# Coefficient spreading in a deformable convolution: four matmuls of 32 columns in place of one of 128

## The chip, the cores and the metric

The kernel runs on one core of a Trainium2 chip. The metric is device time in microseconds (us), the median of several runs. TensorE (PE in the rows) multiplies matrices into the banks of PSUM, VectorE (DVE), ScalarE (ACT) and GpSimd (POOL) work on elements, and SyncE (SP) issues nearly all transfers (DMA). The engines run side by side, each in its own order, and wait for one another through semaphores.

## The reference

Four convolution layers are applied one after the other to x of shape (8, 32, 128, 128), each on the group-normalised input and added to it. The change lies in the second, a deformable 3x3 convolution:

```python
x = x + _L1_conv_ref(_gn(x), L1_conv_w_off, L1_conv_b_off, L1_conv_w_def, L1_conv_b_def)

off = conv2d(x, w_off, b_off, pad=1, dil=1)
off = jnp.clip(off, -1.0, 1.0)
# for each of the 9 taps: py, px = pixel + tap + off; y0, x0 = floor; ly, lx = rest
samp = gather(y0, x0) * w00 + gather(y0, x0 + 1) * w01 + gather(y0 + 1, x0) * w10 + gather(y0 + 1, x0 + 1) * w11
out = jnp.einsum('bckhw,ock->bohw', samp, w_def) + b_def
```

Offsets lie within one pixel, so a sample is the pixel itself plus the differences to its neighbours times the positive and negative halves of the offsets.

## The kernel before

Eight images are worked on in two groups (`g`) of four. Per group the four layers follow one another on the resident array `X`. The deformable layer has two parts: an offset part (offset convolution, clipping, splitting every fp32 offset into three bf16 terms that go to DRAM) and the product part, the stage of the change. The product part runs over 16 tiles of 8 rows (`deform(i)`: the first tile apart, 15 in a hardware loop). A tile has four units (`b`, one image each) of six steps, 24 steps in all.

In each step three products of an image window and a coefficient are made, two on VectorE and one on GpSimd. For VectorE, TensorE first spreads the coefficient from its bf16 terms to all 128 partitions (`spread_coefs`, L1244): the selector `sel` times the stack `st[kind][e]`, once per half tile of 512 pixels, into one of three pairs of banks (`RING`). `kind` 0 uses all 108 rows of the stack; `kind` 1, the products of two offsets, has only 36. VectorE then takes the positive part from PSUM, multiplies it with the window (L1663) and writes one of eight buffers `A`. GpSimd (L845) reads coefficients that a transfer has already spread (`cf`, six buffers). TensorE sums the products with the convolution's weights (`sum_item`, L1270): 32 columns per matmul, so that two products times two halves fill four pieces of 32 columns side by side. The table `SUMMED` fixes how many sums follow the spreads of each step: four products, or two in every fourth step. When a unit is summed ScalarE copies it (L1006); once a tile four joining matmuls (L1280) and VectorE's adding (L1636) close it.

SyncE's queue goes in order, per unit: the first coefficients for GpSimd (L612), the images of the unit (L600, then eight pieces at L604) into one of two sets of buffers as soon as the unit two before it is summed, then five more coefficients, each when GpSimd has freed its buffer. Ahead of every second unit stand the bf16 stacks (L620). The stage's buffers lie in `arena`, where the offset part had its own: the stacks lie over its difference images, so the first loads of the stage wait until those are stored (`hold` is a wait on a semaphore).

The spreading matmul before:

```python
for h in range(HALVES):
    k_rows = VE_ROWS if kind else STKROWS
    last = nc.tensor.matmul(banks(2 * (n % RING) + h), sel[0:k_rows, tap, b % GP, :],
                            st[kind][e][0:k_rows, PX1 * h:PX1 * h + PX1], start=True, stop=True)
```

Of the kernel before, what the change touches and what calls it, by code (L numbers as in the profile page):

```python
# [4 lines left out]
B, C, H, W = 8, 32, 128, 128  # L5
HW = H * W
GB = 4
# [6 lines left out]
N0 = H // R0  # L14
PX0 = R0 * W
R1 = 4
PX1 = R1 * W
# [4 lines left out]
VE_ROWS = 3 * 2 * 2 * 3  # L22
# [5 lines left out]
RING = 3  # L28
# [7 lines left out]
GP = GB // 2  # L36
STKROWS = VE_ROWS + GP_ROWS
# [19 lines left out]
def build(nc, x, w1, b1, fscale, conv_bias, w_off, b_off, w_def, b_def, dw_w, dw_b, pw_w, pw_b, cv_w, cv_b,  # L57
# [23 lines left out]
    with ctx:  # L81
# [3 lines left out]
        def sem(name):  # L85
            return ctx.enter_context(nc.semaphore(name))
# [9 lines left out]
        sel = sb("sel", [P, TAPS, GP, P], bf16)  # L96
# [99 lines left out]
        q = [take(R0, W) for _ in range(2)]  # L196
# [21 lines left out]
        st = [[take(PX0 // 2).bitcast(bf16) for _ in range(GB // GP)] for _ in range(2)]  # L218
# [29 lines left out]
        def banks(b, n=1):  # L248
            return ps[:, b * BANK:(b + n) * BANK]
# [48 lines left out]
        imgs_stored = [sem(f"imgs_stored{u}") for u in range(2)]  # L298
        last_rows_stored = sem("last_rows_stored")
# [8 lines left out]
        stk_loaded = [sem(f"stk_loaded{e}") for e in range(GB // GP)]  # L308
        img_loaded = [sem(f"img_loaded{u}") for u in range(2)]
        spread = sem("spread")  # L310
        cf_loaded = [sem(f"cf_loaded{k}") for k in range(NCF)]
        halves_stored = [sem(f"halves_stored{u}") for u in range(2)]
        perms_turned = sem("perms_turned")
# [47 lines left out]
        IMG0 = 16 * 4  # L361
# [22 lines left out]
        for b in range(GB):  # L384
# [9 lines left out]
            for first, step, many, of_row in ((0, 2, 4, 0), (1, 4, 2, 4)):  # L394
                last = lo + first + step * 3 * many
# [109 lines left out]
        def hold(eng, semaphore, value):  # L505


            eng.wait_ge(semaphore, value)
            eng.sem_inc(phases_begun, 1)
# [5 lines left out]
        def _(sy):  # L515
# [25 lines left out]
            for g in range(NG):  # L541
# [73 lines left out]
                def load_splits(i, c, e):  # L615
                    hold(sy, spread, TILE_VE * c + UNIT_VE * GP * (e + 1))
                    for s, lo, many, step, src in ((0, 0, 6, 4, stk_d[e, ds(i, 1), 1, 0, 0, 0:PX0]),
                                                   (0, VE_ROWS, 12, 2, stk_d[e, ds(i, 1), 0, 0, 0, 0:PX0]),
                                                   (1, 0, 6, 1, stz_d[e, ds(i, 1), 0, 0, 0, 0:PX0])):
                        sy.dma_start(st[s][e][lo:lo + 3 * GP * many],  # L620
                                     placed(src, [[step * 3 * GP * PX0, many], [PX0, 3 * GP], [1, PX0]]))\
                          .then_inc(stk_loaded[e], 16)
# [3 lines left out]
                for i in range(N0 + 1):  # L626
                    if i + 2 < N0:
                        store_images(i + 2)
                    if i == N0 - 1:
                        for k, tile in ((2, E[1]), (3, F[1])):  # L630
                            n = LW if k == 2 else LW - 1
                            sy.dma_start(img_d[k, :, (H + 1) * LW:(H + 1) * LW + n], tile[:, R0 * LW:R0 * LW + n])\
                              .then_inc(last_rows_stored, 16)
                        hold(sy, last_rows_stored, 16 * 2 * (g + 1))
                        for u in range(2):
                            hold(sy, imgs_stored[u], IMG0 * (1 + N0 // 2 * (g + 1)))
                        hold(sy, off_conv, 2 + N0 * (g + 1))
                        for k in range(2):
                            hold(sy, stk_stored[k][0], STK0 * (1 + N0 // 2 * g + 2))
                        load_splits(0, g * N0, 0)  # L640
                        load_images(0, g * N0, 0)
                    if i:
                        store_halves(i - 1)
                    if i < N0:
                        store_splits(0, i)
                    if i:
                        store_splits(1, i - 1)
# [83 lines left out]
        def _(po):  # L731
# [69 lines left out]
            for g in range(NG):  # L801

                for i in range(N0):
                    u = i % 2
# [6 lines left out]
                for x in range(3):  # L811
                    po.memset(xq[x][:, :, 0:2], 0.0)
                    last = po.memset(xq[x][:, :, W + 2:LW], 0.0)
# [3 lines left out]
                for q in range(NQ):  # L817
                    flat = xq[q % 3].rearrange("p h w -> p (h w)")
                    po.wait_ge(xt1_ready, g * NQ + q + 1)
                    for u in range(2):  # L820
                        n = g * N0 + 2 * q + u
# [7 lines left out]
                        po.tensor_tensor(F[u][:, 0:EROWS * LW - 1], E[u][:, 1:EROWS * LW], E[u][:, 0:EROWS * LW - 1],  # L829
                                         ALU.subtract).then_inc(diffs_ready, 1)  # L830

                for u in range(2):
                    for k in range(2):
                        hold(po, stk_stored[k][u], STK0 * (1 + N0 // 2 * (g + 1)))
                with po.Fori(0, N0) as i:
                    c = g * N0 + i
                    for t in range(TILE_STEPS):
                        b, s = t // STEPS, t % STEPS
# [261 lines left out]
        def _(pe):  # L1100
# [66 lines left out]
            for g in range(NG):  # L1167
# [66 lines left out]
                def spread_coefs(c, t, k, n):  # L1234

                    b = t // STEPS
                    e = b // GP
                    _, kind, tap = step_products(t)[k]
                    if n % (GP * UNIT_VE) == 0:
                        pe.wait_ge(stk_loaded[e], 16 * 3 * (c + 1))  # L1240
                    pe.wait_ge(dve_prod, TILE_VE * c + n + 1)
                    for h in range(HALVES):
                        k_rows = VE_ROWS if kind else STKROWS
                        last = nc.tensor.matmul(banks(2 * (n % RING) + h), sel[0:k_rows, tap, b % GP, :],  # L1244
                                                st[kind][e][0:k_rows, PX1 * h:PX1 * h + PX1], start=True, stop=True)
                    last.then_inc(spread, 1)

                def sum_item(c, n):
# [559 lines left out]
```

## Time and profile before

| | us |
|---|---|
| median of 3 runs | 4043.98 (4027.56 to 4049.63) |
| the profiled execution, its own time | 4046.7 |
| its span, first to last instruction | 4044.9 |
| TensorE busy in the span | 3545.2 (88%) |
| VectorE busy | 3117.7 (77%) |
| GpSimd busy | 2182.2 (54%) |
| ScalarE busy | 712.0 (18%) |
| matmuls of the sums, L1270 | 1320.2, 10752 records |
| spreading matmuls, L1244 | 842.8, 3072 records |
| VectorE's products, L1663 | 1789.6, 1536 |

A matmul of fp32 leaves two records in the trace, one of bf16 leaves one. Busy time of TensorE is modelled, and matmuls overlap: a stretch that reads 100% may hold time in which the array takes in nothing, so starts in order of time tell more than busy shares. The clock in the rows is the share of 2.4 GHz that was granted.

### The profile page before, as it was taken

Reading aid. Unit: us, or ns where it says so; the run is one execution under the profiler, and the core shown is the slowest. Engines: PE = TensorE matmul, PEld = TensorE weight load, DVE = VectorE, ACT = ScalarE, POOL = GpSimd, SP = SyncE. Lnnn points to the kernel's source line nnn. Section 1 sums busy time; section 2 is a strip of 40 time slices with the busy share of each in tenths; the row PEclk is TensorE's granted clock in tenths of the full one; section 3 lists DMA queues with packets and bytes.
Section 4 is the critical chain, followed back from the end, with each engine's and each line's share of the span. In section 5 each row is a group of like instructions: output and inputs, shape, how many; then the busy total and the mean of one; then the engine's idle time right before and its main releaser. Section 6 shows DMA issues by size and latency. Waiting matters only on the chain. (4 is left out here: it accounts for less than half of the span.)

```text
span 4044.9 us, 73484 instructions
## 1 busy us (share of the span) xinstructions
PE 3545.2 (88%) x24988; PEld 1092.0 (27%) x25016; DVE 3117.7 (77%) x3139; ACT 712.0 (18%) x779; POOL 2182.2 (54%) x1159
## 2 busy tenths in 40 slices
PE   3865899999999968998777659999999999599969
PEld 2232122222222213443222212222222222144423
DVE  5868788888888866776466878888888888477754
ACT  1366000000000022112434630000000000211134
POOL 3373677877778752221015637787777778322200
PEclk8987999999999989999888879999999999799989
DMA  5877999999999962000887879999999999401016
GB/s 161 215 293 285 303 320 312 312 315 313 312 314 309 316 207 69 24 24 0 227 223 210 335 267 306 309 313 312 308 312 317 311 314 312 159 25 30 12 42 185
DMA packets 294443, 933.84 MB, mean 231 GB/s; under 512 B 47320, under 2 KB 80160, under 8 KB 292256
## 3 DMA queue, kind: packets, MB, share of 16 engines
q1 hardware_dynamic: 293440, 931.38, 72.8%
q8 instruction: 96, 1.57, 0.2%
q10 hardware_dynamic: 864, 0.54, 0.0%
q14 instruction: 43, 0.35, 0.0%
HBM read 742.92 MB, written 153.41 MB: 222 GB/s over the span
## 5 line engine op out<-in xcount | busy, mean ns | idle before, releaser
L1663 DVE SCALAR_TENSOR_TENSOR arena<-ps,arena 128x1024 f32<-128x1024 f32 x1536 | 1789.6, 1217 | 268.0 <-PE ps L1244 227.2
L845 POOL TENSOR_TENSOR arena<-arena 128x1024 f32<-128x1024 f32 x768 | 1664.3, 2188 | 554.6 <-PE ps L1270 301.8
L1270 PE MATMUL ps<-arena,wq 128*32 128x512 f32 (+1 forms) x10752 | 1320.2, 602 | 8.1 <-POOL arena L845 8.1
L1244 PE MATMUL ps<-arena,sel 108*128 108x512 bf16 (+1 forms) x3072 | 842.8, 384 | 25.8 <-DVE arena L1593 13.9
L1270 PEld LDWEIGHTS ps<-arena,wq 128*32 128x32 f32 (+1 forms) x10752 | 272.5, 109 | 683.1 <-issue 615.7
L1244 PEld LDWEIGHTS ps<-arena,sel 108*128 108x128 bf16 (+1 forms) x3072 | 205.8, 97 | 929.6 <-DVE arena L1663 552.3
L1317 PE MATMUL ps<-arena,conv1T 128*128 128x512 f32 x768 | 352.6, 621 | 107.5 <-POOL arena L477 83.9
L1006 ACT ACTIVATE arena<-ps 128x512 f32<-128x512 f32 x128 | 76.5, 598 | 2053.1 <-PE ps L1270 2053.1
L472 POOL TENSOR_TENSOR arena<-arena 128x576 f32<-128x576 f32 x32 | 46.3, 1447 | 539.1 <-DVE arena L472 439.7
L1317 PE MATMUL ps<-arena,conv2T 128*128 128x512 f32 x768 | 335.5, 593 | 0.0
L808 POOL TENSOR_TENSOR X<-arena 128x1024 f32<-128x1024 f32 x32 | 77.7, 2427 | 324.2 <-DVE arena L1570 324.2
L1748 DVE TENSOR_TENSOR X<-ps,X 32x512 f32<-32x512 f32 x224 | 240.2, 1072 | 3.8
L1317 PEld LDWEIGHTS ps<-arena,conv1T 128*128 128x128 f32 x768 | 152.4, 200 | 306.9 <-issue 278.4
L1202 PE MATMUL ps<-arena,woffT 32*32 32x512 f32 x4608 | 184.3, 669 | 34.7 <-ACT arena L944 25.6
L1186 PE MATMUL ps<-arena,w0S 96*32 96x512 f32 x1536 | 182.3, 630 | 24.8 <-issue 23.0
L1317 PEld LDWEIGHTS ps<-arena,conv2T 128*128 128x128 f32 x768 | 145.5, 190 | 191.3 <-issue 191.3
L1213 PE MATMUL ps<-arena,swap 128*128 128x512 bf16 x164 | 67.3, 568 | 134.7 <-DVE arena L1593 134.4
L1379 DVE BATCH_NORM_STATS2 bnst<-X 128x6 f32<-128x512 f32 (+1 forms) x256 | 162.3, 679 | 19.2 <-DMA X<-in_x_dram 14.8
L1364 PE MATMUL ps<-arena,w3S 96*32 96x512 bf16 x2304 | 140.0, 388 | 33.5 <-DMA arena<-arena 30.2
L1774 DVE SCALAR_TENSOR_TENSOR arena<-arena,vec 128x1024 f32<-128x1024 f32 x32 | 41.1, 1284 | 148.8 <-ACT arena L1088 121.4
L824 POOL TENSOR_TENSOR arena<-arena 128x1188 f32<-128x1188 f32 x32 | 87.4, 2730 | 106.6 <-DMA padded_images<-arena 94.5
L1701 DVE TENSOR_TENSOR arena<-arena,ps 128x512 f32<-128x512 f32 x64 | 43.8, 684 | 110.4 <-PE ps L1317 107.5
(182 smaller groups left out, 2445.3 us busy)
## 6 DMA issues: line engine op xcount, KB each, us to landing
arena<-offset_halves SPq DMA_DIRECT2D x768, 512.0 KB, 7.5
arena<-padded_images SPq DMA_DIRECT2D x1024, 164.8 KB, 5.7
padded_images<-arena SPq DMA_DIRECT2D x128, 528.0 KB, 5.4
arena<-padded_images SPq DMA_DIRECT2D x128, 494.2 KB, 6.3
arena<-in_x_dram SPq DMA_DIRECT2D x88, 384.0 KB, 9.3
arena<-arena SPq DMA_DIRECT2D x64, 438.4 KB, 7.5
offset_splits<-arena SPq DMA_DIRECT2D x32, 768.0 KB, 4.0
arena<-corners SPq DMA_DIRECT2D x128, 148.5 KB, 2.8
```

The costliest lines, as they stand in the source:

```text
L808: po.tensor_tensor(X[:, PADR + i * R0:PADR + (i + 1) * R0, :], y[u], r[u], ALU.add).then_inc(x0_done, 1)
L824: po.tensor_tensor(E[u], flat[:, at + LW:at + LW + EROWS * LW], flat[:, at:at + EROWS * LW], ALU.subtract).then_inc(diff_step, 1)
L845: po.tensor_tensor(A[x % NA], cf[t % NCF], window(1 + kind, b, tap), ALU.mult)\
L1186: last = nc.tensor.matmul(rows(banks(2 * (i % 4) + h)[C * b:C * b + C]), w0S[0:3 * C, b, ky, :], stk0[i % NSTK][0:3 * C, b, at:at + R1, :] ...
L1202: last = nc.tensor.matmul(rows(banks(b)[C * j:C * j + C]), woffT[lo:lo + C, t, :], xq[x][lo:lo + C, a:a + 4, 1 + t % 3:1 + t % 3 + W], sta ...
L1244: last = nc.tensor.matmul(banks(2 * (n % RING) + h), sel[0:k_rows, tap, b % GP, :], st[kind][e][0:k_rows, PX1 * h:PX1 * h + PX1], start=Tr ...
L1270: last = nc.tensor.matmul(rows(banks(6 + b % 2))[C * q:C * q + C], weights, source, start=of_unit < 2, stop=of_unit >= NITEMS // GB - 2)
L1317: last = nc.tensor.matmul(banks(k).rearrange("p (h t) -> p h t", t=T2), weights[:, y, k, :], source[:, k, ds(y, R2) if conv == 0 else ds(R ...
L1364: nc.tensor.matmul(rows(banks(2 * h + n)[C * b:C * b + C]), w3S[0:3 * C, term, ky, :], sgnk[i % NSGN][b][0:3 * C, at + ky:at + ky + 4, 0:W ...
L1379: nc.vector.bn_stats(bnst[:, ds(c, 1), :].rearrange("p a b -> p (a b)"), X[:, ds(c * 4 + PADR, 4), :].rearrange("p h w -> p (h w)")).then_ ...
L1663: stt(out=A[x % NA], in0=rows(banks(2 * (n % RING), 2)), scalar=0.0, in1=window(1 + kind, b, tap), op0=ALU.max, op1=ALU.mult).then_inc(dve ...
L1748: last = nc.vector.tensor_tensor(dst, banks(4 + 2 * u + par)[C * k:C * k + C, :].rearrange("p (h t) -> p h t", t=T2), dst, ALU.add)
```

## The change

One spreading matmul of 128 columns becomes four of 32 columns. Each takes its 32 columns of the selector, streams the same stack and writes its quarter of the partitions of the same bank; only the last of the eight per coefficient increments the semaphore `spread`. Both kinds now contract over 108 rows. For kind 1 the rows above 36 meet zeros of the selector; so that they hold finite numbers, GpSimd clears the two stacks of kind 1 once per group, after the offset part's images are stored, and SyncE waits for that (`rest_cleared`) ahead of the stage's first loads.

```diff
+        rest_cleared = sem("rest_cleared")
...
                         for k in range(2):
                             hold(sy, stk_stored[k][0], STK0 * (1 + N0 // 2 * g + 2))
+                        hold(sy, rest_cleared, g + 1)
                         load_splits(0, g * N0, 0)
                         load_images(0, g * N0, 0)
...
+                for u in range(2):
+                    hold(po, imgs_stored[u], IMG0 * (1 + N0 // 2 * (g + 1)))
+                hold(po, last_rows_stored, 16 * 2 * (g + 1))
+                for e in range(GB // GP):
+                    last = po.memset(st[1][e], 0.0)
+                last.then_inc(rest_cleared, 1)
...
                     for h in range(HALVES):
-                        k_rows = VE_ROWS if kind else STKROWS
-                        last = nc.tensor.matmul(banks(2 * (n % RING) + h), sel[0:k_rows, tap, b % GP, :],
-                                                st[kind][e][0:k_rows, PX1 * h:PX1 * h + PX1], start=True, stop=True)
+                        for q in range(4):
+                            last = nc.tensor.matmul(banks(2 * (n % RING) + h)[C * q:C * q + C],
+                                                    sel[0:STKROWS, tap, b % GP, C * q:C * q + C],
+                                                    st[kind][e][0:STKROWS, PX1 * h:PX1 * h + PX1], start=True, stop=True)
                     last.then_inc(spread, 1)
```

On TensorE a step of the stage, two coefficients and two products' sums, stands like this before (`wq` are the weights of the sums):

```order
L1244 MATMUL ps<-arena,sel 128x512 [waits dve_prod]
L1244 MATMUL ps<-arena,sel 128x512
L1244 MATMUL ps<-arena,sel 128x512 [waits dve_prod]
L1244 MATMUL ps<-arena,sel 128x512
L1270 MATMUL ps<-arena,wq 32x512 [waits dve_prod]
L1270 MATMUL ps<-arena,wq 32x512
L1270 MATMUL ps<-arena,wq 32x512 [waits pool_prod]
L1270 MATMUL ps<-arena,wq 32x512
```

and like this after, with lines moved by nine or ten:

```order
L1253 MATMUL ps<-arena,sel 32x512 [waits dve_prod]
L1253 MATMUL ps<-arena,sel 32x512 x7
L1253 MATMUL ps<-arena,sel 32x512 [waits dve_prod]
L1253 MATMUL ps<-arena,sel 32x512 x7
L1280 MATMUL ps<-arena,wq 32x512 [waits dve_prod]
L1280 MATMUL ps<-arena,wq 32x512
L1280 MATMUL ps<-arena,wq 32x512 [waits pool_prod]
L1280 MATMUL ps<-arena,wq 32x512
```

The order and the waits are the same; 4 matmuls of 128 columns are 16 of 32.

On SyncE, at the turn from the offset part to the products, the first loads of the stage stood before as

```order
L632 DMA padded_images<-arena 128x132
L632 DMA padded_images<-arena 128x131
L620 DMA arena<-offset_splits 36x1x1024 [waits last_rows_stored,imgs_stored0,imgs_stored1,off_conv,stk_stored00,stk_stored10,spread]
L620 DMA arena<-offset_splits 72x1x1024
L620 DMA arena<-product_splits 36x1024
L600 DMA arena<-padded_images 96x1x1318 [waits prod_summed]
L604 DMA arena<-padded_images 32x1318 x8
L592 DMA offset_halves<-arena 256x1x512 [waits halves_multiplied]
```

and now

```order
L633 DMA padded_images<-arena 128x132
L633 DMA padded_images<-arena 128x131
L621 DMA arena<-offset_splits 36x1x1024 [waits last_rows_stored,imgs_stored0,imgs_stored1,off_conv,stk_stored00,stk_stored10,rest_cleared,spread]
L621 DMA arena<-offset_splits 72x1x1024
L621 DMA arena<-product_splits 36x1024
L601 DMA arena<-padded_images 96x1x1318 [waits prod_summed]
L605 DMA arena<-padded_images 32x1318 x8
L593 DMA offset_halves<-arena 256x1x512 [waits halves_multiplied]
```

One wait is added, and everything behind it in the queue stands behind that wait.

On GpSimd the two clearings stand between the last difference image of the offset part and the product loop:

```order
L831 TENSOR_TENSOR arena<-arena 128x1187 [waits diff_step]
L839 MEMSET arena 128x1024 [waits imgs_stored0,imgs_stored1,last_rows_stored]
L839 MEMSET arena 128x1024
L844 UNCONDITIONAL_BRANCH [waits stk_stored00,stk_stored10,stk_stored01,stk_stored11]
L844 ISA
L852 ISA [waits img_loaded0]
```

Before, the branch into the loop followed the last difference image directly.

## Rows read from the trace of the kernel before

**Rows 1.** The page, parts 1 and 5: busy us (share) xinstructions; a group's busy, mean.

```profile
PE 3545.2 (88%) x24988; PEld 1092.0 (27%) x25016; DVE 3117.7 (77%) x3139; ACT 712.0 (18%) x779; POOL 2182.2 (54%) x1159
...
L1270 PE MATMUL ps<-arena,wq 128*32 128x512 f32 (+1 forms) x10752 | 1320.2, 602 | 8.1 <-POOL arena L845 8.1
```

**Rows 2.** Stretches of the product part: length, busy per engine, clock, DMA share, GB/s.

```profile
600.00:800.00 200.00, 200.00 (x1366) 46.87 (x1364) 177.18 (x159) 7.17 (x12) 159.20 (x75) 1.00 0.97 316
...
3000.00:3100.00 100.00, 100.00 (x684) 23.45 (x682) 89.14 (x81) 3.58 (x6) 78.49 (x37) 1.00 0.97 316
```

**Rows 3.** Order of time, ScalarE: start, us, copies of summed units, [idle before].

```profile
508.85 0.60 ACT L1006 ACTIVATE arena<-ps 128x512 f32<-128x512 f32 x1 [20.02 <-PE ps L1270]
...
1428.67 0.60 ACT L1006 ACTIVATE arena<-ps 128x512 f32<-128x512 f32 x1 [18.75 <-PE ps L1270]
...
2991.28 0.60 ACT L1006 ACTIVATE arena<-ps 128x512 f32<-128x512 f32 x1 [16.95 <-PE ps L1270]
...
3025.03 0.60 ACT L1006 ACTIVATE arena<-ps 128x512 f32<-128x512 f32 x1 [18.75 <-PE ps L1270]
...
3056.89 0.60 ACT L1006 ACTIVATE arena<-ps 128x512 f32<-128x512 f32 x1 [16.95 <-PE ps L1270]
```

**Rows 4.** Order of time, TensorE, inside a tile.

```profile
2973.57 1.14 PE L1244 MATMUL ps<-arena,sel 108*128 108x512 bf16 x4
2974.64 1.92 PE L1270 MATMUL ps<-arena,wq 96*32 96x512 f32 x16
2976.49 1.04 PE L1244 MATMUL ps<-arena,sel 108*128 108x512 bf16 x4
2977.46 1.06 PE L1270 MATMUL ps<-arena,wq 128*32 128x512 f32 x8
2978.46 1.14 PE L1244 MATMUL ps<-arena,sel 108*128 108x512 bf16 x4
```

**Rows 5.** Order of time, TensorE, in the last layer.

```profile
3971.45 2.13 PE L1364 MATMUL ps<-arena,w3S 96*32 96x512 bf16 x36
3973.50 1.12 PE L1368 MATMUL ps<-X,skipS 128*128 128x512 f32 x2
```

**Rows 6.** Groups by line and form: weight loads, busy us, mean ns.

```profile
L1244 PEld LDWEIGHTS ps<-arena,sel 108*128 108x128 bf16 x2304 | 163.4, 98 | 752.8 <-DVE arena L1663 468.8 <-issue 194.4
...
L1364 PEld LDWEIGHTS ps<-arena,w3S 96*32 96x32 bf16 x2304 | 57.1, 97 | 132.4 <-issue 78.9 <-DVE arena L1777 6.5
```

**Rows 7.** Groups by line: GpSimd's clearing of the selector at the program's start.

```profile
L741 POOL MEMSET sel<- 128x2304 bf16 x1 | 2.0, 2022 | 0.0
```

**Rows 8.** Order of time, SyncE's queue, at the turn to the second product part.

```profile
2379.77 1.79 SPq L620 DMA_DIRECT2D arena<-offset_splits  x2
...
2389.39 1.01 SPq L585 DMA_DIRECT2D product_splits<-arena  x1
2391.88 0.53 SPq L592 DMA_DIRECT2D offset_halves<-arena  x1
```

**Rows 9.** Order of time, SyncE's queue, the images of one unit.

```profile
3025.15 0.62 SPq L600 DMA_DIRECT2D arena<-padded_images  x1
3025.95 5.17 SPq L604 DMA_DIRECT2D arena<-padded_images  x8
```

**Rows 10.** The line L604 from 600 to 1400 us: durations (ns), issue to landing.

```profile
L604 SPq DMA_DIRECT2D arena<-padded_images x391: 472/473/556, 607.4 to 1400.0; - x196
...
DMA to landing us min/median/max: 3.0/5.6/8.7
```

**Rows 11.** Order of time, VectorE: first products of two units.

```profile
3003.43 2.36 DVE L1663 SCALAR_TENSOR_TENSOR arena<-ps,arena 128x1024 f32<-128x1024 f32 x2 [0.29 <-PE ps L1244]
...
3037.09 2.35 DVE L1663 SCALAR_TENSOR_TENSOR arena<-ps,arena 128x1024 f32<-128x1024 f32 x2 [0.28 <-PE ps L1244]
```

**Rows 12.** Waits from 600 to 1200 us: who waited for whom, us, times, longest.

```profile
POOL arena L845 <- DMA arena<-padded_images: 41.4, 22, 4.3
```

## The prediction

> **What bounds the kernel now.** I read the page's first two parts, then the stretches, the groups, the order in time on TensorE, and last the images' transfers. Over the whole span TensorE is busy 88% and VectorE 77% [rows 1]. The change touches one stage, the deformable convolution, which runs twice, 16 tiles each time. There TensorE shows 100 of 100 us, at the full clock (1.00, the 2.4 GHz level), VectorE 89.14, GpSimd 78.49, and the DMA engines 0.97 [rows 2]. Two units are close to full, so the question is which of them sets the pace.
>
> The pace itself comes from ScalarE's copy of a finished unit (one image of a tile; four units a tile): the first of tile 1 at 508.85, that of tile 15 at 1428.67, so 919.8 us for 14 tiles or 65.7 us each [rows 3]. It is as regular as a program that waits for nothing: two units take 33.75 and 31.86 us [rows 3], 65.6 us together.
>
> One step of the loop is a block of coefficient matmuls (L1244) followed by a block of sums (L1270). Starts in order of time [rows 4]: coefficients at 2973.57, sums at 2974.64 (1.07 later), coefficients at 2976.49 (1.85 later), sums at 2977.46 (0.97 later), coefficients at 2978.46 (1.00 later). The 1.85 holds 16 records of sums and the 1.00 holds 8. Four column pieces run side by side, so 8 more records are two more groups of four: 0.85 us, or 0.43 us a group. Then 1.00 is two groups (0.86) and 0.14 left over, 1.85 is four (1.72) and 0.13 left over. For the coefficients, four matmuls of 512 columns at 2.4 GHz stream in 4 x 0.213 = 0.85 us, against 0.97: 0.12 left over; the block with the 36-row form takes 0.10 more, 0.22 left over. These leftovers stand where the shape in the array changes: 128 columns to 32, back again, and 108 rows to 36. That is what the change removes.
>
> **The change part by part.** *Shape changes.* A tile has 24 steps; 18 have 16 records of sums and 6 have 8 (18 x 16 + 6 x 8 = 336 records, the 10752 of the page [rows 1] over 32 tiles), 12 have the 36-row form. Removed: 24 x 0.13 after the sums, 12 x 0.12 and 12 x 0.22 after coefficients, together 3.1 + 1.4 + 2.6 = 7.1 us a tile. As a cross-check, what stays is 96 groups of coefficients at 0.213 (20.5), 84 of sums at 0.43 (36.1) and the 1.7 us of the four joining groups of L1280 at the same 0.43: 58.3 us, and 65.7 - 7.1 = 58.6.
>
> *Four matmuls for one.* 3072 become 12288. Their price has a very near row: the last stage runs 32-column bf16 matmuls of 96 rows, four side by side, 36 of them from 3971.45 to the next kind at 3973.50, 2.05 us for nine groups with one shape change in it [rows 5]. That is at most 0.228 us a group, and 0.21 to 0.22 without the change of shape. By 0.228 a tile would take 1.4 us more. So 58.3 to 60.0 us of TensorE a tile; I take 58.5. Each small matmul also brings its own weight load: a load takes 98 ns for 128 columns and 97 ns for 32 [rows 6], so four cost 388 ns where one cost 98. They are hidden in the last stage, where 36 loads lie inside the same 2.05 us.
>
> The Trainium skill speaks against the change here: "TensorEngine Tiling (Array Packing)", Gotcha 2, says that column tiling excludes the fast weight load. The two loads of rows 6 agree with that, and an estimate by it with nothing hidden is the second rival; the last stage's 2.05 us says that the loads are hidden.
>
> *The 36-row product now reads 108 rows.* I cost it at nothing: it streams the same 512 columns, and the shape change that it brought is counted above.
>
> *Clearing and its wait.* GpSimd gets two memsets of 128x1024 bf16 per stage. The nearest, 128x2304 bf16, took 2022 ns [rows 7], so 0.9 us each. They wait for the last image rows, as SyncE does just before it issues the coefficient rows at 2379.77 [rows 8]; those issues now come about 2.0 us later. Behind them in SyncE's queue stand the first images and three stores, then the store of the last halves at 2391.88 [rows 8]. Images and stores run back to back until 2390.40 (2389.39 and 1.01), so 1.5 of the 2.0 us vanish in the gap before 2391.88 and 0.5 us stays, on the path to the first coefficients of GpSimd. Twice that is 1 us; bounds 0 and 4.
>
> *What is late next.* If nothing else bound, 7.1 x 32 = 227 us would go. Three things stand close. VectorE's 89.14% of 65.6 us is 58.5 us a tile, as much as TensorE keeps; GpSimd's 78.49% is 51.5 [rows 2]. The images are the tight one. Their buffers are two, so the load for a unit is issued when the unit two before it is summed. From first issue to landing: 0.8 us to the first of eight pieces, 4.7 to the last (5.17 us for eight, whose last takes 0.47), then 5.6 us to landing, with 3.0 and 8.7 as ends [rows 9, 10]: 11.1 us, 8.5 to 14.2. Then VectorE's twelve products and the last sums: from 3003.43 to the copy at 3025.03 is 21.6, from 3037.09 to 3056.89 is 19.8 [rows 3, 11]. With 0.3 us to issue and start, a tile's loop is 2 x 11.4 + 41.4 = 64.2 us, only 1.4 below today's pace; GpSimd already waited 22 times for images in nine tiles, 41.4 us [rows 12]. The change shortens that loop too, since the products follow TensorE's steps: each 20 us hold some 7.3 of the 24 steps, 7.1 x 7.3 / 24 = 2.2 us less. So 59.8 us a tile with the median landing, 66 with the slowest. The other reading of the transfers is the busy share: 0.97 to 0.98 of 65.7 us is 64 us, if every busy packet had to be busy.
>
> I take the middle of 59.8 and 64: 62.0 us a tile. It is 3.7 less for 32 tiles, 118 us, less 1 for the clearing: 117 us. The profiled execution's own time is 4046.7 us, so **3930 us**; the median of the three runs is 2.7 us lower, and I leave that inside the range.
>
> **The rivals.** *First: TensorE's whole saving arrives.* The transfers prove elastic and a tile runs at 58.5 us: 4046.7 - 7.2 x 32 + 1 = 3817; below 3855 counts as this case. For it: 0.97 is a share of busy time, which doesn't say that a packet could not be quicker. Against: GpSimd's waits [rows 12].
>
> *Second, slower: weight loads that don't hide.* Place: each group of four in L1244. If four loads of 97 ns stand in line before their matmuls, a group takes 0.388 instead of 0.213, 96 x 0.175 = 16.8 us more a tile, 9.7 after the saving: 4046.7 + 310 = 4357. It decides from 0.287 us a group (0.213 + 7.1/96): above that the kernel is slower. Against it stands the 2.05 us of rows 5.
>
> *Third: it doesn't do what it says, since the leftover belongs to the number format.* Coefficients are bf16 and sums fp32, so most changes of shape are changes of format too. Only 108 to 36 rows changes shape alone, 0.10 us. If the others stay, 12 x 0.10 x 32 = 38 us go: 4009. Against: that one shape-only step costs as much as the mixed ones. The Trainium skill, "TensorEngine Tiling (Array Packing)", Key Properties, has it that a change of tiling mode drains the engine, which puts the cost on the shape; no run here has yet parted the two.
>
> *Fourth: the images bound it already.* Transfers don't get faster and landings stretch under the denser load, up to the 14.2 us above. Then a tile stays at some 65.3 us, and the time is 4046.7 - 0.4 x 32 + 1 = 4035. TensorE would wait in front of its coefficients instead of draining.
>
> **How the numbers follow.** About 0.5%, 20 us, is what a measurement of this kernel can tell from no change. Forecast, 59.5 to 64.2 us a tile or 3848 to 4000: 0.60. First rival 0.12, third 0.11, fourth 0.10, second 0.04, other delays of a few per cent 0.03. The range reaches from 3835 to 4020: it holds the forecast, the third rival and the upper part of the first, and leaves out the rest, about 0.2. Faster by over 0.5% (below 4024): 0.60 + 0.12 + 0.11 and a little of the fourth, 0.85. Within 0.5%: 0.09. Slower: 0.06.
>
> **What would show it.** In the new profile, coefficients should start 0.43 us after the last group of sums with no 0.13 left over, a block should be 0.86 to 0.9 us to the next sums, and TensorE's idle time should name VectorE or the image transfers as what ended it. GpSimd's and VectorE's waits for images should grow well beyond 41.4 us in nine tiles, the DMA share should stay at 0.97 or rise with the GB/s above 316, and ScalarE's copies should stand 60 to 64 us apart per tile and no longer evenly. Leftovers that stay at the fp32 blocks speak for the third rival, groups above 0.23 us for the second. The forecast is wrong if landings move: 1 us per image is 2 us a tile, 64 us in all.

## The result and the profile after

The changed kernel takes 3989.0 us (median of four runs, 3979.9 to 4002.5); the kernel before, in the same session, 4040.9. The ratio is 0.9877, with a 95% interval from 0.9854 to 0.990: 1.2% faster. The forecast was 3930: the time lies inside the range of 3835 to 4020, but of the 117 us that were forecast 52 came. The profiled execution has a span of 3977.8 us, 67.1 less than before.

TensorE, order of time inside a tile of the kernel after (start, us, engine and line, form, count); L1253 are the coefficients, L1280 the sums:

```profile
2966.71 1.04 PE L1253 MATMUL ps<-arena,sel 108*32 108x512 bf16 x16
2967.57 1.90 PE L1280 MATMUL ps<-arena,wq 128*32 128x512 f32 x16
2969.29 1.04 PE L1253 MATMUL ps<-arena,sel 108*32 108x512 bf16 x16
...
2975.33 1.03 PE L1253 MATMUL ps<-arena,sel 108*32 108x512 bf16 x16
2976.19 1.03 PE L1280 MATMUL ps<-arena,wq 128*32 128x512 f32 x8
2977.05 1.25 PE L1253 MATMUL ps<-arena,sel 108*32 108x512 bf16 x16
2978.12 1.91 PE L1280 MATMUL ps<-arena,wq 128*32 128x512 f32 x16
```

Starts again, against [rows 4]: coefficients to sums 0.86 us (1.07 and 0.97 before), 16 records of sums 1.72 (1.85 before), 8 records 0.86 (1.00 before). Every leftover is gone, at the steps from bf16 to fp32 and at those from 36 rows alike. The last block is 1.07 long, but nothing drains there: it is one of those that wait for VectorE (below).

The pace: ScalarE's copies of summed units, first of tile 1 and of tile 15, and between them the last unit of a tile, the four of the next, and one more:

```profile
502.39 0.60 ACT L1015 ACTIVATE arena<-ps 128x512 f32<-128x512 f32 x1 [19.98 <-PE ps L1280]
...
1060.35 0.60 ACT L1015 ACTIVATE arena<-ps 128x512 f32<-128x512 f32 x1 [12.39 <-PE ps L1280]
1083.05 0.60 ACT L1015 ACTIVATE arena<-ps 128x512 f32<-128x512 f32 x1 [22.11 <-PE ps L1280]
1096.71 0.60 ACT L1015 ACTIVATE arena<-ps 128x512 f32<-128x512 f32 x1 [13.06 <-PE ps L1280]
1112.18 0.60 ACT L1015 ACTIVATE arena<-ps 128x512 f32<-128x512 f32 x1 [14.88 <-PE ps L1280]
1125.18 0.60 ACT L1015 ACTIVATE arena<-ps 128x512 f32<-128x512 f32 x1 [12.39 <-PE ps L1280]
1146.53 0.60 ACT L1015 ACTIVATE arena<-ps 128x512 f32<-128x512 f32 x1 [20.76 <-PE ps L1280]
...
1402.48 0.60 ACT L1015 ACTIVATE arena<-ps 128x512 f32<-128x512 f32 x1 [21.70 <-PE ps L1280]
```

(1402.48 - 502.39) / 14 is 64.3 us a tile where [rows 3] gave 65.7; in the second group it is 64.0 after 66.2. The tiles are no longer even: they take 61.4 to 69.0 us, where 22 of 28 took 65.62 before. Inside a tile the units were uneven before, too: in the mean units 0 to 3 came 19.7, 14.3, 17.6 and 14.3 us after the unit ahead of each. Now units 1 to 3 come sooner, after 13.7, 16.2 and 13.0 us, but unit 0 comes later, after 21.3 (in the rows 22.7, 1060.35 to 1083.05, and 21.3, 1125.18 to 1146.53). Something is waited for there. A stretch of the stage (length, busy per engine in the order PE, PEld, DVE, ACT, POOL, then clock, DMA share, GB/s), of the kernel before

```profile
600.00:1300.00 700.00, 698.92 (x4778) 164.15 (x4780) 619.01 (x555) 25.70 (x43) 553.68 (x256) 1.00 0.98 314
```

and after, with its waits from 600 to 1200 us (who waited for whom, us, times, longest):

```profile
600.00:1300.00 700.00, 665.76 (x8032) 243.23 (x8028) 627.27 (x568) 25.72 (x43) 567.75 (x262) 0.98 1.00 321
```

```profile
POOL arena L854 <- DMA arena<-padded_images: 71.6, 25, 5.5
...
DVE arena L1673 <- DMA arena<-padded_images: 34.3, 14, 4.5
PE ps L1253 <- DVE arena L1673: 27.0, 15, 3.7
```

TensorE went from 100% busy to 95%, the DMA share from 0.98 to 1.00, the rate from 314 to 321 GB/s. GpSimd's waits for images rose from the 41.4 us of [rows 12] to 71.6 in the same 600 us, VectorE's rose from 4.9 to 34.3, and TensorE waits for VectorE behind them. The chain, unit 0 of one tile, by SyncE's and VectorE's rows:

```profile
1048.26 0.62 SPq L601 DMA_DIRECT2D arena<-padded_images  x1
1049.07 5.17 SPq L605 DMA_DIRECT2D arena<-padded_images  x8
```

```profile
1053.93 4.62 DVE L1673 SCALAR_TENSOR_TENSOR arena<-ps,arena 128x1024 f32<-128x1024 f32 x4 [0.22 <-PE ps L1253]
1063.07 4.62 DVE L1673 SCALAR_TENSOR_TENSOR arena<-ps,arena 128x1024 f32<-128x1024 f32 x4 [4.53 <-DMA arena<-padded_images]
```

VectorE stands for 4.53 us until the images issued at 1048.26 have landed, 14.6 us later. The loop of the two buffers closes over unit 0 and unit 2. Its parts, means over 24 looped tiles (3 to 14 of each group), from the landings in both traces:

| us, unit 0 + unit 2 | before | after |
|---|---|---|
| copy of the unit two before, to issue of the images | 0.23 + 0.12 | 1.01 + 0.14 |
| issue to last landing | 11.50 + 10.15 | 13.24 + 11.22 |
| landing to VectorE's first product | 0.89 + 1.84 | 0.22 + 0.96 |
| first product to the copy | 21.28 + 19.75 | 19.78 + 17.34 |
| sum | 65.8 | 63.9 |

The products became 3.9 us shorter, and VectorE's slack of 2.7 shrank to 1.2. But the same transfers now land 2.8 us later and are issued 0.8 us later.

The waits cost clock as well: in the stretch after, the granted clock is 0.98 in the mean. TensorE's rows around the wait just shown, and the 3.4 us in which the clock fell to its 1.2 GHz level (columns as in the stretches above):

```profile
1060.07 0.62 PE L1253 MATMUL ps<-arena,sel 108*32 108x512 bf16 x8
1064.35 1.04 PE L1253 MATMUL ps<-arena,sel 108*32 108x512 bf16 x8 [3.66 <-DVE arena L1673]
1065.18 2.88 PE L1280 MATMUL ps<-arena,wq 96*32 96x512 f32 x16
1067.89 1.03 PE L1253 MATMUL ps<-arena,sel 108*32 108x512 bf16 x16
```

```profile
1063.76:1067.14 3.38, 2.79 (x20) 0.87 (x24) 3.38 (x4) 0.00 (x0) 3.38 (x2) 0.50 0.76 291
```

The sums at 1065.18 take 2.71 us to the next block where 1.72 is usual. Such falls, of 3.4 or 6.8 us, stand in 15 of the 24 tiles, each at the end of an idle time of TensorE of 2 to 4 us; in the kernel before none of these tiles has one. In the 15 tiles unit 0 takes 20.4 us from its first product to the copy, in the other nine 18.7. Over all 24 that is 1.0 us a tile, which stands in the 19.78 of the table. Whether a tile would be shorter by as much without the falls isn't shown: where the waits vanish, in the runs with fewer bytes or better placed transfers below, the falls all but vanish with them.

### The profile page after: what moved, and what is told of

It reads as the page before. It is cut to its first block and busy times, and to the rows that moved or that the text cites. A ratio compares the mean times of both kernels' runs of the same rounds, so it can differ in the third digit from the quotient of the medians.

```text
span 3977.8 us, 91956 instructions
## 1 busy us (share of the span) xinstructions
PE 3405.9 (86%) x34232; PEld 1342.0 (34%) x34232; DVE 3099.4 (78%) x3139; ACT 712.4 (18%) x779; POOL 2186.2 (55%) x1163
## 3 DMA queue, kind: packets, MB, share of 16 engines
q8 instruction: 105, 1.72, 0.2%
## 5 line engine op out<-in xcount | busy, mean ns | idle before, releaser
L1673 DVE SCALAR_TENSOR_TENSOR arena<-ps,arena 128x1024 f32<-128x1024 f32 x1536 | 1769.4, 1214 | 224.8 <-DMA arena<-padded_images 129.7
L1280 PE MATMUL ps<-arena,wq 128*32 128x512 f32 (+1 forms) x10752 | 1335.7, 604 | 7.6 <-POOL arena L854 7.6
L1253 PE MATMUL ps<-arena,sel 108*32 108x512 bf16 x12288 | 862.2, 385 | 116.4 <-DVE arena L1673 95.8
L1253 PEld LDWEIGHTS ps<-arena,sel 108*32 108x32 bf16 x12288 | 349.2, 97 | 804.5 <-issue 430.1
L1280 PEld LDWEIGHTS ps<-arena,wq 128*32 128x32 f32 (+1 forms) x10752 | 376.3, 111 | 499.3 <-issue 284.8
L1389 DVE BATCH_NORM_STATS2 bnst<-X 128x6 f32<-128x512 f32 (+1 forms) x256 | 162.2, 679 | 18.7 <-DMA X<-in_x_dram 14.3
L1211 PEld LDWEIGHTS ps<-arena,woffT 32*32 32x32 f32 x4608 | 89.2, 111 | 128.3 <-issue 108.1
```

Source lines behind the costliest of these rows:

```text
L1211: last = nc.tensor.matmul(rows(banks(b)[C * j:C * j + C]), woffT[lo:lo + C, t, :], xq[x][lo:lo + C, a:a + 4, 1 + t % 3:1 + t % 3 + W], sta ...
L1253: last = nc.tensor.matmul(banks(2 * (n % RING) + h)[C * q:C * q + C], sel[0:STKROWS, tap, b % GP, C * q:C * q + C], st[kind][e][0:STKROWS, ...
L1280: last = nc.tensor.matmul(rows(banks(6 + b % 2))[C * q:C * q + C], weights, source, start=of_unit < 2, stop=of_unit >= NITEMS // GB - 2)
L1389: nc.vector.bn_stats(bnst[:, ds(c, 1), :].rearrange("p a b -> p (a b)"), X[:, ds(c * 4 + PADR, 4), :].rearrange("p h w -> p (h w)")).then_ ...
L1673: stt(out=A[x % NA], in0=rows(banks(2 * (n % RING), 2)), scalar=0.0, in1=window(1 + kind, b, tap), op0=ALU.max, op1=ALU.mult).then_inc(dve ...
```

## Experiments

### Fewer bytes: is TensorE's saving there at all?

The transfers of GpSimd's coefficients were halved in the loop, in the changed kernel, in the kernel before, and in one with only a part of the change.

```diff
-                                 placed(src, [[0, C], [GP * PX0, PARTS], [1, PX0]])).then_inc(cf_loaded[n % NCF], 16)
+                                 placed(src, [[0, C], [GP * PX0, PARTS], [1, px]])).then_inc(cf_loaded[n % NCF], 16)
...
-                    load_tile(i)
+                    load_tile(i, px=PX0 // 2)
```

> The changed kernel, with the transfers that spread GpSimd's coefficients cut to half their columns in the 15 looped tiles of each group (24 transfers of 256 KB a tile in place of 512 KB; GpSimd multiplies what an earlier tile left in the other half, so this half of the work is left out). Everything on the engines stays. Theory: TensorE's saving of 7.1 us a tile is real, and only the images and transfers keep it back. Then a tile falls from 64.1 to the 58.5 us that TensorE and VectorE keep: about 30 x 5.6 = 168 us less than the changed kernel, near 3812 us. Rival: something on the engines (VectorE's products, the ring of banks, weight loads) sets 64 us: then about 3980, at least 3915.

> The kernel before, with the same cut of GpSimd's coefficient transfers to half (same part left out). Theory: TensorE bounds the kernel before, so a tile falls only from 65.7 and 66.2 to TensorE's 65.6: 4030 to 4040 us. Rival: the images bound it already: clearly below 4000. The difference to the changed kernel with the same cut is then the change's worth on TensorE alone: 7.1 x 32 = 227 us by the prediction's sum.

The third kernel has, beside the cut, one matmul in place of the four:

```diff
-                        for q in range(4):
-                            last = nc.tensor.matmul(banks(2 * (n % RING) + h)[C * q:C * q + C],
...
+                        last = nc.tensor.matmul(banks(2 * (n % RING) + h), sel[0:STKROWS, tap, b % GP, :],
```

> One matmul of 128 columns as before, but both kinds over 108 rows, with the clearing and its wait, and the same cut of GpSimd's coefficient transfers to half (same part left out). It keeps the change of columns and takes out the change from 108 to 36 rows alone. Theory: 12 of these a tile at 0.10 us: 1.2 us a tile, 64.4 us, about 36 us less than the kernel before with the same cut, near 4000. The rest of the 7.1 us, 5.9 a tile, then belongs to the columns. Rival (cost of a 36-row form is that of any change): 2 x 0.12 x 12 = 2.9 us a tile, near 3945.

| fewer bytes | time, us | ratio to before, 95% | us a tile, groups 1 and 2 |
|---|---|---|---|
| kernel before | 4030.9 | 0.9984 (0.9970 to 0.9999) | 65.6, 65.6 |
| one matmul, 108 rows | 3997.5 | 0.9905 (0.9879 to 0.9930) | 64.4, 64.4 |
| changed kernel | 3857.7 | 0.9548 (0.9522 to 0.9575) | 59.7, 59.7 |

The kernel before hardly gains: TensorE bounded it. The changed kernel falls by 131 us against its whole form, with the clock at 1.00. So the change is worth 5.9 us a tile on the engines, 173 us in all: 1.24 from the 36-row form (12 steps of 0.10, as expected) and 4.7 from the columns. It isn't the 7.1 of the sum, and the stretch of the changed kernel with fewer bytes says why:

```profile
600.00:1300.00 700.00, 697.41 (x8644) 254.60 (x8640) 676.95 (x612) 28.14 (x47) 613.52 (x282) 1.00 0.90 240
```

VectorE is busy for 676.95 of 700 us, 97%. TensorE waits for it where a tile has VectorE's additional work on finished tiles; some blocks in order of time:

```profile
1038.66 1.31 PE L1253 MATMUL ps<-arena,sel 108*32 108x512 bf16 x16
1039.80 1.89 PE L1280 MATMUL ps<-arena,wq 128*32 128x512 f32 x16
1041.52 1.31 PE L1253 MATMUL ps<-arena,sel 108*32 108x512 bf16 x16
1042.65 1.89 PE L1280 MATMUL ps<-arena,wq 96*32 96x512 f32 x16
...
1049.76 1.90 PE L1280 MATMUL ps<-arena,wq 128*32 128x512 f32 x16
1051.48 1.04 PE L1253 MATMUL ps<-arena,sel 108*32 108x512 bf16 x16
1052.34 1.90 PE L1280 MATMUL ps<-arena,wq 96*32 96x512 f32 x16
```

The coefficients at 1038.66 take 1.14 us to the next sums, those at 1041.52 take 1.13, where those at 1051.48 take 0.86. This tile has four such blocks, which are late by 0.98 us together: most of the 1.2 us that the sum of the engines missed.

### Earlier issue: the loop's waits, or the rate of the transfers?

The wait ahead of a unit's images was loosened, and then the images were also put ahead of the first coefficient transfer.

```diff
-                    hold(sy, prod_summed, SUM0 + TILE_PRODS * c + UNIT_PRODS * (b - 1))
+                    first_unit = isinstance(c, int) and c == 0 and b == 0
+                    hold(sy, dve_prod, 1 if first_unit else RING + TILE_VE * c + UNIT_VE * (b - 1))
+                    hold(sy, pool_prod, 1 if first_unit else NCF + TILE_GP * c + STEPS * (b - 1))
+                    hold(sy, prod_summed, SUM0 + TILE_PRODS * c + UNIT_PRODS * (b - 2) + 13)
```

> The changed kernel with all transfers whole; only the wait ahead of a unit's images is another one. It waits for the products of the unit two before (VectorE's and GpSimd's) and the sums that read its image directly, not for all sums of that unit. In the changed kernel the images of units 0 and 2 are issued when that unit is summed, 3.4 to 3.8 us after VectorE's last product. Theory A, the loop of the two buffers (issue, landing, products, sums) sets 64.1 us: two such stretches go, some 6.8 us, a tile falls to the engines' 58.5 to 60: 3810 to 3860. Theory B, the transfers' rate sets it (DMA share 1.00 at 321 GB/s, 16.0 packets at once of 16.4 at most): at most 3% of a tile is left, 62.3 to 64 us: 3920 to 3980.

The time is 3991.5 us (0.9891, 0.9865 to 0.9917), that of the changed kernel, with 63.9 and 64.5 us a tile. But it tells little: on average the images were still issued 3.0 to 7.1 us after VectorE's last product, since SyncE stood at coefficients. So the second edit:

```diff
-                        load_coefficients(i, c, b, 0)
                         load_images(i, c, b)
+                        load_coefficients(i, c, b, 0)
```

> The changed kernel with the products' wait ahead of the images, as in the run before, and a unit's images now also stand ahead of its first coefficient transfer in SyncE's queue. In the run before, the images were still issued 3.0 to 7.1 us after VectorE's last product of the unit two before, since SyncE stood at a coefficient transfer that waits for GpSimd's first product of the unit between. Now nothing but the products should hold them: issue 0.5 to 2 us after that product. Theory A, the two buffers' loop sets the tile: 58.5 to 60 us, 3810 to 3860. Theory B, the transfers' rate sets it: issued earlier, the images land later by as much, 62.3 to 64 us a tile, 3920 to 3985.

Units 1 to 3 were now issued 0.5 to 1.8 us after that product (unit 0 still 4.0), and landed 14.6 to 16.5 us later in place of 10.2 to 11.3. The time rose to 4020.9 us (0.9973, 0.9957 to 0.9989), a tile to 66.3 and 65.0: worse than theory B's 62.3 to 64, and against theory A. Waits from 600 to 1200 us:

```profile
POOL arena L857 <- DMA arena<-offset_halves: 120.1, 35, 6.0
```

GpSimd no longer waits for images but for its coefficients, 120.1 us. Two things are mixed in this. All transfers land later: the images as said, and a unit's coefficients 9.7 to 11.8 us after their issue in place of 6.5 to 9.0. That is theory B's mechanism: what is issued sooner takes its time from what stands beside it. But a unit's first coefficients, which now stand behind its nine image transfers in SyncE's queue, are also issued 4.1 us after their buffer is free in place of 0.6. How much of the rise belongs to each, no run parted.

### Which transfers are slow

In the trace's transfer records one packet carries a row of 5272 bytes of the images. In the changed kernel such packets take 284 ns in the mean with a median of 244, and go in the main in two kinds: 46% stand near 202 ns, 42% above 300.

> The changed kernel with the nine image transfers of a unit in another order: the one of 96 partitions (three rows of each channel, one element apart) last instead of first. In the changed kernel the first 160 of a unit's 352 image packets of 5272 bytes take 312 to 374 ns, the last 130 take 204 to 214, and all packets between slow down together. Theory P, that one transfer makes the slow stretch: then the first packets take some 205 ns and the last 96 are slow. Rival Q, the first image packets are slow whichever they are: then nothing changes. The time should stay within 3950 to 4000 in both cases, since all bytes are still moved.

> The changed kernel with that transfer of 96 partitions split into three of 32 partitions, one for each of the three shifts (same bytes, two more transfers a unit). If its form (three overlapping rows of a channel behind one another) makes the slow stretch, all packets take some 205 ns and, if the transfers' rate is the bound, a tile falls to 59 to 62 us: 3830 to 3920. If not, 3970 to 4010, a little slower by two more issues of 0.64 us on SyncE's queue a unit.

> The changed kernel without that transfer of 96 partitions in the 15 looped tiles of a group (a tiny one stands in its place; the sums that read the images directly then use what the first tile left, so this part is left out). By bytes alone 0.51 MB a unit go, 10% of 20.6 MB a tile: 58.5 us, TensorE's own, near 3812 if the transfers' rate is the bound, with the first remaining image packets still above 300 ns. If that transfer makes the slow stretch, the remaining packets take some 205 ns and the DMA share falls well below 0.9.

The first kernel moves the one transfer (L601) behind the eight of L605; the second cuts it:

```diff
+                    for r in range(3):
+                        sy.dma_start(img[0][b % 2][r:3 * C:3].rearrange("p h w -> p (h w)")[:, 0:ILOAD],
+                                     img_d[0, C * b:C * b + C, ds(i * R0 * LW + first - 1 + r, ILOAD)])\
+                          .then_inc(img_loaded[b % 2], 16)
```

With it last, the slow packets are last: the first 160 of a unit now take 212 to 251 ns (the first 16 of them 308), the last 112 mostly 276 to 344. The time stays, 3993.3 us (0.9907, 0.9889 to 0.9925): the image packets' mean fell to 262 ns, but the coefficients' packets that start among them (52 units of the first group) now take 241 ns in the mean in place of 193. Split in three it was slow again, and the time rose to 4062.7 (1.0067, 1.0046 to 1.0088), where 4010 was the most that was expected. Without it a tile takes 59.6 us and the program 3844.2 (0.9531, 0.9512 to 0.9550), with a DMA share of 0.94, where well below 0.9 was expected; the remaining image packets have a median of 202 ns and 312 at the 90th percentile. So slowness went with the bytes, but not all of it, and what slows the rest stays open: the table below has 204 at the 90th percentile for a kernel in which the same eight transfers stand beside a larger one.

What sets that transfer apart, whole or in three, is where its rows go: partitions 3c to 3c+2, 0 to 95 in all, while the rows of the others lie four apart over all 128.

> The changed kernel with the transfer of 96 partitions laid out as the others are: its rows go to partitions 4c, 4c+1, 4c+2 of channel c in place of 3c, 3c+1, 3c+2, and a fourth shift fills 4c+3, whose weights are zero (128 partitions; 0.17 MB more a unit, 3% of a tile's bytes; the sums that read it contract over 128 rows in place of 96, same columns). With that transfer last, the last packets were the slow ones (276 to 344 ns) and the first took 212 to 242, so it is this transfer that slows all; split in three it still did. Theory M, the slowness comes from where its rows go (16 DMA engines that write partitions 6 at a time, across those that others write 8 at a time): then all packets of 5272 bytes take some 205 ns, and if the rate of transfers is the bound a tile falls to 59 to 61 us, 3820 to 3885. Rival N, it comes from what is read (one source, three times a row): packets stay above 300 ns, and the additional bytes cost 1 to 3 us a tile: 4000 to 4080.

> As the run that split the image transfer of 96 partitions into three of 32, with the same sources, sizes and number of transfers; only the rows' places differ: partitions 4c, 4c+1, 4c+2 of channel c in place of 3c, 3c+1, 3c+2 (4c+3 isn't loaded, its weights are zero). It parts the place from the fourth shift and the whole 128 partitions of the run that was quick. Theory M, the places make the slow stretch: packets of 5272 bytes take some 205 to 215 ns, and a tile of 67 us in that run falls to 61 to 63: 3890 to 3950. Rival N, it was the form of the one transfer of 128 partitions: packets stay at 285 and a tile at 67: 4050 to 4080.

In both the weights of these sums are built for rows 4c to 4c+2; the transfer is one of 128 partitions or three of 32:

```diff
-                    sy.dma_start(img[0][b % 2][0:3 * C].rearrange("p h w -> p (h w)")[:, 0:ILOAD],
-                                 placed(src, [[FULL, C], [1, 3], [1, ILOAD]])).then_inc(img_loaded[b % 2], 16)
+                    sy.dma_start(img[0][b % 2].rearrange("p h w -> p (h w)")[:, 0:ILOAD],
+                                 placed(src, [[FULL, C], [1, PARTS], [1, ILOAD]])).then_inc(img_loaded[b % 2], 16)
```

```diff
-                        sy.dma_start(img[0][b % 2][r:3 * C:3].rearrange("p h w -> p (h w)")[:, 0:ILOAD],
+                        sy.dma_start(img[0][b % 2][r:P:PARTS].rearrange("p h w -> p (h w)")[:, 0:ILOAD],
```

| image packets, 600 to 1400 us | mean, median, 90th percentile, ns | us a tile | time, us | ratio, 95% |
|---|---|---|---|---|
| changed kernel | 284, 244, 398 | 64.3, 64.0 | 3989.0 | 0.9877 (0.9854 to 0.9900) |
| three of 32, rows 3c+r | 286, 268, 389 | 66.9, 67.3 | 4062.7 | 1.0067 (1.0046 to 1.0088) |
| three of 32, rows 4c+r | 216, 202, 209 | 62.3, 63.2 | 3934.3 | 0.9750 (0.9718 to 0.9781) |
| one of 128, rows 4c+r | 212, 202, 204 | 60.6, 60.9 | 3885.8 | 0.9628 (0.9601 to 0.9655) |

The two kernels with three transfers read the same rows in the same pieces and differ in the partitions, and with them in the sums that read these rows, which contract over 128 partitions in place of 96: 128 us. The wider sums aren't what gains: the kernel before has them in a run below and keeps its 65.6 us a tile. One transfer of 128 moves 3% more bytes than the changed kernel and is 103 us quicker. Its stretch, against the one of the changed kernel above:

```profile
600.00:1300.00 700.00, 692.07 (x8556) 265.65 (x8548) 668.84 (x606) 27.50 (x46) 603.43 (x279) 1.00 0.99 353
```

353 GB/s where 321 was all that the full DMA share gave: the share said that the engines had packets, not that they could move no more. From 600 to 1400 us the image packets keep 6.3 of the 16 DMA engines busy in the changed kernel and 5.3 with the transfer of 128, bytes added and all. The coefficients' packets, over the same time, are as slow as before: 189 and 192 ns in the mean, 265 and 262 at the 90th percentile.

The Trainium skill, "SBUF — State Buffer", section "Door 1: The DMA port swizzle", has it that a partition's number picks one of 16 ports, with bit 6 choosing between two halves. By that rule 64 of the rows 0 to 95 fall on one half of the ports and 32 on the other, while rows 4c+r fall evenly; the pair of runs above agrees. That it is this unevenness, and not another property of the place, no run here has parted.

### Is the better transfer worth it alone?

> The kernel before (one spreading matmul of 128 columns) with the image transfer of 128 partitions of the run before. Theory: the kernel before is bound by TensorE at 65.6 us a tile, so quicker transfers alone give next to nothing: 65.6 us, 4025 to 4040. What they gave to the changed kernel (60.7 in place of 64.1 us a tile) is then worth only together with the change. Rival: the transfers bound the kernel before too: below 4000.

> The changed kernel with the image transfer of 128 partitions, the products' wait ahead of the images, and the images ahead of the unit's first coefficient transfer. With the slow stretch gone from the image packets, a tile of 60.7 us still waits 0.2 to 0.9 us for the images of units 0 and 2. If issue time now counts, a tile falls to the 59.6 us of the two runs with lighter transfers: 3840 to 3860. If the transfers' rate still counts alone, 60.5 to 61.5: 3875 to 3905.

The kernel before with the new transfer takes 4029.5 us (0.9984, 0.9974 to 0.9994): 65.6 us a tile, TensorE's. So the spreading in 32 columns gives 1.2%, the transfer 0.2%, both 3.7%: each raises a bound under which the other is hidden. With the earlier issue added to both, 3893.0 us (0.9650, 0.9628 to 0.9672) and 61.0 and 61.5 us a tile: an earlier issue gains nothing here either. The best kernel here is the changed one with the transfer of 128 partitions, 3885.8 us.

## Why the prediction was right or wrong

- **Shape changes, 7.1 us a tile: right in kind, 5.9 in size.** All three kinds of leftover are gone, and the 36-row part measured 1.24 us a tile for 1.2 expected. On the engines 5.9 of the 7.1 arrive; most of the rest are the blocks that wait for VectorE (0.98 us in the tile shown), which the prediction put at the same 58.5 us without a price for being out of step.
- **The loads of four small matmuls hide: right.** L1253 now loads weights 12288 times at 97 ns, and 16 matmuls still take 0.86 us. The Trainium skill's Gotcha 2 in "TensorEngine Tiling (Array Packing)" agrees with the trace as far as a load of 32 columns takes as long as one of 128; it costs nothing here. The second rival (unhidden loads, 4357) is out.
- **The number format (third rival, 4009): refuted.** The time lies 20 us from it by coincidence. bf16 to fp32 costs nothing once the shape stays, as the starts after the change show. That agrees with the Trainium skill, "TensorEngine Tiling (Array Packing)", Key Properties, by which a change of tiling mode drains the engine.
- **What is late next: the images, named rightly.** Waits for images grew, the tiles became uneven, the DMA share rose to 1.00, as the signs to look for said.
- **"I take the middle of 59.8 and 64: 62.0 us a tile": this is the step that failed.** Measured 64.1 in the mean of both groups. 59.8 came from the buffers' loop with landings of the old median, 11.1 us. The loop was the right one, but its landings are 24.5 us for the two units in place of 22.2, and issue and slack 2.3 in place of 0.6: 4.0 us a tile that this bound lacked. A landing isn't a price of its own in a loop whose other transfers fill all engines (DMA share 1.00): as the products got shorter, the landings grew from 21.7 to 24.5 us. The lighter transfers, which took 131 us off the changed kernel, show that the transfers held it back; the run with images issued ahead points the same way, with the order of the queue mixed in.
- **The products in that loop, 41.4 less 4.4: 37.0 forecast, 37.1 measured, in part by luck.** They hold the 1.0 us a tile of the clock's falls, which the prediction, with the clock full throughout, put at nothing; without them they would be 36.1.
- **64 us from the DMA share as full work: the nearer bound, its exactness luck.** The measured 64.1 holds the clock's falls, and a share of 0.99 moved 353 GB/s with better placed rows. The 2.1 us a tile above 62.0, 67 us in 32 tiles, account for the 65 us of gain that did not come; the text itself priced a landing 1 us later at 64. How they divide between transfers and clock stays open, with 1.0 us a tile as the most that the falls' own time can explain.
- **Fourth rival (images bound already, 4035):** right that landings stretch under denser load, wrong on the kernel before, which was TensorE's, as its 65.6 us with lighter transfers show.
- **First rival (the whole saving, 3817):** reached by no run. Nearest come 3857.7 and 3844.2 with a part of the work left out, and 3885.8 with all of it and other transfers.
- **The clearing, about 1 us for two stages: not to be seen apart.** The two memsets take 1.84 us together, as estimated from [rows 7].

## What to carry to other kernels

When the bound goes, price the next one by what its resource can move in a tile, not by today's latencies: the DMA share of 0.97 to 0.98 of 65.7 us gave 64 us, nearer to the measured 64.1 than the loop's 59.8. Ask what a new wait costs beside its own length: here TensorE's clock fell with it. A full DMA share is still no floor, since packets can be slow; look at whether equal packets take equal time, and try the rows of a transfer on the partitions as its neighbours have them. Two edits at two bounds close to one another are to be judged together: here 1.2% and 0.2% alone, 3.7% together.

## What the runs showed of the hardware that was not expected

- One transfer into partitions 0 to 95 slows packets beside it: 42% of the image packets of 5272 bytes take over 300 ns instead of 202, 284 in the mean. With its rows four apart the image packets take 212 in the mean and 204 at the 90th percentile. With that transfer last, the coefficients' packets of 4096 bytes that start among the images took 241 ns in place of 193; over the whole stage these packets take the same with either place (189 and 192 ns).
- Slowness is left with the better transfer, too: packets of 4096 bytes that start in the 8 us behind a load of the stacks, which fill 36 and 72 rows, take 210 to 236 ns in the mean, those between mostly 170 to 200. That these loads are the cause wasn't tried.
- Two more transfers a unit cost 74 us (4062.7 against 3989.0). Their issues alone would explain 2 x 0.64 x 120 looped units, 154 us, if all lay on the path, and 0 if none did; what the cost consists of stays open.
- At the end of idle times of TensorE of 2 to 4 us the granted clock fell to 1.2 GHz for 3.4 or 6.8 us in 15 of 24 tiles, and unit 0 took 20.4 us in place of 18.7 from first product to copy.
